# A convolutional attention block on one core: one wait of TensorE hoisted, four convolution centres and three groups of convolution taps placed elsewhere

## The chip, the core and the metric

The kernel runs on one core of a Trainium2 chip. The core's engines are TensorE (PE; its weight loads are listed apart as PEld), VectorE (DVE), ScalarE (ACT), GpSimd (POOL) and SyncE (SP), which here only issues transfers. Each runs its own instruction list in order and meets the others through semaphores. The metric is the device time of one execution in microseconds (us), lower is better.

## The reference

128 images of 384 channels and 14 x 14 pixels (196) go through one block with a residual:

```python
x = x + conv_ref(_gn(x), ...)            # _gn: group norm, 32 groups

q = conv1x1_bn(x, qw, ...)               # 8 heads x 32
k = conv1x1_bn(x, kw, ...)               # 8 heads x 32
v4 = conv1x1_bn(x, vw, ...)              # 8 heads x 128 = 1024 channels
vl = depthwise_3x3(v4) * lv_s + lv_t     # 9 taps per channel
attn = q @ k^T * SCALE + ab[:, BIAS_IDXS]
attn = th1w @ attn + th1b                # mixes the 8 heads
attn = softmax(attn)
attn = th2w @ attn + th2b                # mixes the 8 heads again
o = relu(attn @ v + vl)
out = conv1x1_bn(o, pw, ...)             # 1024 -> 384 channels
```

## The kernel before

The images are worked through in 64 pairs (`PAIRS`). `rounds` writes the step of a pair three times: for the first pair, as the body of a loop over the 62 middle ones, and for the last. The step is written out by hand for each engine, so the order of work is the order of the code, and the semaphores say who waits for whom. In a step of pair t, TensorE does in this order:

1. twelve qkv tiles (`qkv_tile`, helper line 320), which land in turn in the two banks of PSUM tensor `psA`; between them four units of raw scores (line 376);
2. the first third of the projection of the pair before (`project`, also line 320);
3. fourteen logit matmuls (line 431, one for two attention rows, n = 0 to 13) into the four banks of `psL` and `psM`, with the other two thirds of the projection behind n = 3 and n = 7;
4. fourteen "uses", the second mixing of heads (line 451), again over the four banks of `psL` and `psM`. Use 4 and later ones wait on `s_mix_sb`, the count of banks that ScalarE has copied out (line 637): use 4 wants the first copy;
5. eight units u = 0 to 7 of attention times values (line 473), in turn in the two banks of `psA`. Unit u works on channel chunks 2(u // 2) and 2(u // 2) + 1 of image u % 2, with the mixed attention `attn` (it lies in the buffer `qa`) and the values `vt` (in the buffer `shared`). From u = 2 on, a unit waits until VectorE has added the result of unit u - 2 to the convolution (`s_add`, line 822). The next pair's first qkv tile needs the first bank back, and so the add of u = 6.

ScalarE, beside evacuating PSUM, does 28 exps (line 618, one per attention row; they are two instructions each, the exp and the read of its sum), and for each of the eight channel chunks one "centre" (`conv_centre`, line 505): the middle tap of the 3 x 3 convolution with scale and shift, which begins the accumulator `acc` (in the buffer `shared`). The centres of chunks 0 to 3 stand among the qkv tiles. Those of chunks 4 and 5 stand behind exp row 7 and those of 6 and 7 behind row 15, each pair ahead of the evacuation of a third of the projection (`projected`, line 548). After row 27 follow the fourteen copies of the mixed attention (line 637), with two copies of values (line 541) between them, and then the relus (lines 512 and 513).

VectorE owns the other eight taps of each chunk: 64 instructions per pair (`conv`, line 737), taken from one iterator `todo` two chunks at a time, in the order in which `convs(count)` asks for them. The sums stand in PSUM (`psC`); the first tap of a chunk reads the centre from `acc` ("psC<-vpad,par,shared"), the last writes to `acc` ("shared<-vpad,par,psC"). Between the taps it copies scores (line 753), transposes the values (`turn`, line 762), adds bias and takes the row minimum of the logits (line 782), inverts the row sums (lines 797 and 800) and does the adds of line 822. In the loop over u it asks for one tap behind each add, and at u = 6 for all that is left (`convs(64)`), since the add of u = 6 waits for all 64 taps (`s_conv`). The numbers handed to `convs` are 14, then 2, 2, 2, 5 behind the score copies, 3 behind the first `turn`, 3 behind the second, 7 behind logit 7, 2 behind logit 13, 18 behind the second inverse, and 6 times 1: 64, so that nothing is left at u = 6.

GpSimd normalises the next pair, multiplies the mixing weights by the inverse row sums (`mixw`, line 891), adds the residual (line 861), reorders values (line 879) and takes the low halves of the relu outputs (line 872).

Of the kernel before, what the change touches and what calls it, by code (L numbers as in the profile page):

```python
# [43 lines left out]
def build(nc, A, out):  # L44
# [4 lines left out]
    with ExitStack() as ctx:  # L49
# [266 lines left out]
        def _(pe):  # L316
# [64 lines left out]
            def step(t, first, last):  # L381

                if first:
                    pe.wait_ge(s_wlo, 1)
                pe.wait_ge(s_xhi, t + 1)
                pe.wait_ge(s_xlo, t + 1)
                for m in range(2):
                    if not first:
                        pe.wait_ge(s_add, 8 * t - 1 + m)
                    qkv_tile(m, 4 + m).then_inc(s_v_mm, 1)  # L390
                    if first and m == 0:
                        bias_table()
                if first:
                    pe.wait_ge(s_wlo, 2)
                for m in range(4):
                    if m < 2:
                        pe.wait_ge(s_v_sb, VT * t + m + 1)
                    else:
                        pe.wait_ge(s_qk_sb, 4 * t + m - 1)
                    qkv_tile(m, m).then_inc(s_qk_mm, 1)  # L400
                for m in range(2, VT):
                    if m >= 4:
                        pe.wait_ge(s_v_sb, VT * t + m - 1)
                    else:
                        pe.wait_ge(s_qk_sb, 4 * t + m + 1)
                    if first and m == 4:
                        pe.wait_ge(s_wlo, 3)
                    qkv_tile(m, 4 + m).then_inc(s_v_mm, 1)
                    if m < 6:
                        head_scores(t, first, m - 2)  # L410
                if first:
                    pe.wait_ge(s_v_sb, VT)
                else:
                    project(t, 0, True)
                if not last:
                    pe.wait_ge(s_v_sb, VT * (t + 1))
                    pe.wait_ge(s_stat, 4 * (t + 1))
                    group_sums(t + 1)

                for n in range(RES):  # L420
                    img, b0 = n // 7, 2 * (n % 7)
                    if n == 0:
                        pe.wait_ge(s_score_a, 8 * t + 8)
                        pe.wait_ge(s_score_v, 8 * t + 8)
                    if n % 7 == 0:
                        pe.wait_ge(s_moved[2 * img], MOVES * (t + 1))
                    if n % 7 == 3:
                        pe.wait_ge(s_moved[2 * img + 1], MOVES * (t + 1))
                    if n >= 4:
                        pe.wait_ge(s_score, 28 * t + 2 * n - 6)  # L430
                    nc.tensor.matmul(logit_bank(n)[:, 0:2 * PIX], kron1[:, :, :].rearrange("p g i -> p (g i)"),  # L431
                                     by_head[:, img, b0 * PIX:(b0 + 2) * PIX], start=True, stop=True
                                     ).then_inc(s_logit_mm, 1)
                    if n in (3, 7) and not first:
                        if n == 3 and not last:
                            pe.wait_ge(s_gs, t + 2)
                        project(t, n // 4 + 1, True)

                if first:
                    pe.wait_ge(s_ones_in, 16)  # L440
                for use, (img, n) in enumerate(USES):
                    if use < 4:
                        pe.wait_ge(s_score, 28 * t + 22 + 2 * use)
                    else:
                        pe.wait_ge(s_mix_sb, 14 * t + use - 3)
                    pe.wait_ge(s_exp, 28 * t + 14 * img + 2 * n + 2)
                    pe.wait_ge(s_mixw, 8 * t + 4 * img + group(2 * n + 1) + 1)
                    bank = mix_bank(use)[:, 0:4 * HP].rearrange("p (j g b i) -> p j g b i", j=2, g=NH, b=2)
                    for jc in range(2):
                        for b in range(2):  # L450
                            mm = nc.tensor.matmul(bank[:, jc, :, b, :],  # L451
                                                  probs[0:HP + 1, img, 2 * n + b, jc * HALF:(jc + 1) * HALF],
                                                  mixw[0:HP + 1, img, 2 * n + b, :].rearrange("p (g i) -> p g i", g=NH),
                                                  start=True, stop=True)
                    mm.then_inc(s_mix_mm, 1)
                if first:
                    pe.wait_ge(s_wplo, VT)
                else:
                    pe.wait_ge(s_pout, 3 * t)
                if not last:  # L460
                    pe.wait_ge(s_gs, t + 2)

                for u in range(8):
                    n, img = divmod(u, 2)
                    if n == 0:
                        pe.wait_ge(s_vt_sb[img], 2 * (t + 1))
                        pe.wait_ge(s_mix_sb, 14 * t + 7 * img + 7)
                    if u >= 2:
                        pe.wait_ge(s_add, 8 * t + u - 1)
                    for e in range(2):  # L470
                        g = 2 * n + e
                        for jc in range(2):
                            mm = nc.tensor.matmul(psA[:, u % 2, e * PIX:(e + 1) * PIX],  # L473
                                                  vt[0:HALF, img, jc, g * D:(g + 1) * D], attn[:, img, jc, g, :],
                                                  start=(jc == 0), stop=(jc == 1))
                    mm.then_inc(s_av_mm, 1)
# [6 lines left out]
        def _(act):  # L483
# [13 lines left out]
            def conv_centre(t, first, c):  # L497

                act.wait_ge(s_v_sb, VT * t + c + 1)
                if not first and c % 2 == 0:  # L500
                    act.wait_ge(s_olo, 6 * (t - 1) + c + 2) if c < 6 else act.wait_ge(s_olo_v, 2 * t)
                if c >= VT // 2:
                    act.wait_ge(s_logit_mm, 14 * t + c - 2)
                src = vpad[:, c, PITCH + 1:PITCH + 1 + ACC_ROWS * PITCH].rearrange("p (r w) -> p r w", w=PITCH)
                nc.scalar.activation(acc[:, c, :].rearrange("p (r w) -> p r w", w=RES), src[:, :, 0:RES],  # L505
                                     ACT.Identity, bias=l_t[:, c:c + 1], scale=taps[:, c, 4:5]).then_inc(s_conv0, 1)
# [38 lines left out]
            def projected(t, m):  # L545

                act.wait_ge(s_proj_mm, 3 * (t - 1) + m + 1)
                nc.scalar.activation(proj[:, m, :], psA[:, m % 2, 0:COLS], ACT.Identity, bias=p_t[:, m:m + 1],
                                     scale=p_s[:, m:m + 1]).then_inc(s_pout, 1)

            def step(t, first, last):
# [53 lines left out]
                if first:  # L605
                    act.wait_ge(s_wp, 16)
                    nc.scalar.copy(wp_hi[:, :, :], stage_p).then_inc(s_wphi, 1)
                if not first:
                    projected(t, 0)
                if not last:  # L610
# [3 lines left out]
                for n in range(2 * RES):  # L614
                    img, b = divmod(n, RES)
                    act.wait_ge(s_score, 28 * t + n + 1)
                    row = keys(img, b)
                    nc.scalar.activation(row, row, ACT.Exp,  # L618
                                         bias=nmax[:, img, b:b + 1], scale=-1.0,
                                         accum_out=rowsum[:, img, b:b + 1]).then_inc(s_exp, 1)  # L620
                    if n in (7, 15):
                        which = 1 if n == 7 else 2
                        conv_centre(t, first, 2 * which + 2)
                        conv_centre(t, first, 2 * which + 3)
                        if not first:
                            projected(t, which)
                for use, (img, n) in enumerate(USES):
                    act.wait_ge(s_mix_mm, 14 * t + use + 1)
                    if use == 0:
# [24 lines left out]
        def _(dve):  # L654
# [85 lines left out]
            def step(t, first, last):  # L740
# [30 lines left out]
                    dve.wait_ge(s_wlo, CT)  # L771
                for u in range(4):
                    score_copies(u)
                    convs(2 if u < 3 else 5)
                turn(0)
                convs(3)
                for n in range(RES):
# [15 lines left out]
                    if n == 10:  # L793
# [1 line left out]
                        if not first:  # L795
                            dve.wait_ge(s_mixw, 8 * t)
                        nc.vector.reciprocal(rinv[:, 0, :], rowsum[:, 0, :]).then_inc(s_rinv, 1)  # L797
                convs(2)
                dve.wait_ge(s_exp, 28 * t + 28)
                nc.vector.reciprocal(rinv[:, 1, :], rowsum[:, 1, :]).then_inc(s_rinv, 1)  # L800
                convs(18)

                if first:
                    dve.wait_ge(s_wplo, VT)
# [177 lines left out]
```

## Time and profile before

| | |
|---|---|
| median of 3 runs | 4400.64 us (4400.11 to 4400.83) |
| the profiled execution's own time | 4400.64 us |
| its span in the profile | 4398.8 us |
| TensorE matmul / weight load busy | 99% / 89% |
| VectorE / ScalarE / GpSimd busy | 87% / 76% / 38% |
| TensorE clock granted | 0.999 of full speed |

The profile is one execution of the program. The span is the time from the first to the last instruction in the trace. A share of busy time is a mean over the whole span and doesn't say who waits for whom; the views by waits and by time do. The program repeats every 68.2 us or so, once per pair, and the rows further down are mostly of one pair in the middle of the run.

### The profile page before, as it was taken

The page shows a single profiled execution, that of the slowest core. Times are in us where ns is not written, and L with a number is a line of the kernel's source. Part 1 is how long each engine was busy: PE and PEld are TensorE (multiplying, and loading weights), DVE is VectorE, ACT ScalarE, POOL GpSimd, SP SyncE. Part 2 cuts the span into 40 slices and gives each one's busy share as a digit, 9 for nine tenths or more (in the row PEclk, how much of TensorE's full clock was granted, in tenths as well). Part 3 has the DMA queues.
Part 4 walks back from the last instruction along what each step waited for, and adds up shares of the span by engine and source line. Part 5 has one row for each costly group of instructions (what it writes and reads, how often), then busy time and mean ns, then how long its engine had stood idle before and what let it go on. Part 6 is the DMA issues. An engine that isn't in the chain of part 4 may idle for free.

```text
span 4398.8 us, 99947 instructions
## 1 busy us (share of the span) xinstructions
PE 4338.9 (99%) x28802; PEld 3893.0 (89%) x28802; DVE 3825.3 (87%) x9120; ACT 3323.5 (76%) x8252; POOL 1654.1 (38%) x1672
## 2 busy tenths in 40 slices
PE   7999999999999999999999999999999999999999
PEld 6889898898888988989888888898988988989888
DVE  8888888888888888888888888888888888888887
ACT  6777777777777777777777777777777777777776
POOL 3433334333343343333433334333343343333433
PEclk9999999999999999999999999999999999999999
DMA  5554545545556455454554655545545455454553
GB/s 161 163 161 128 173 145 155 166 124 172 148 146 173 127 167 157 132 173 139 159 164 123 174 147 149 171 124 172 151 139 173 133 161 160 129 173 146 154 166 113
DMA packets 448284, 669.84 MB, mean 152 GB/s; under 512 B 23315, under 2 KB 340867, under 8 KB 448261
## 3 DMA queue, kind: packets, MB, share of 16 engines
q1 hardware_dynamic: 448262, 669.57, 52.3%
q8 instruction: 11, 0.18, 0.0%
q14 instruction: 11, 0.09, 0.0%
HBM read 356.15 MB, written 313.33 MB: 152 GB/s over the span
## 4 chain that ended last, share of the span: by engine, by line
PE 78%; issue 11%; DVE 8%; ACT 2%; DVEq 0%; POOL 0%; DMA 0%; ACTq 0%; SPq 0%; POOLq 0%
PE psA L320 48%; PE psA L473 12%; PE psL L431 6%; PE psM L431 6%; DVE psC L737 5%; PE psL L376 5%; ACT probs L618 2%; PE psM L451 2%; DVE probs L782 1%; DVE shared L822 1%; DVE nmax L782 1%; DVE shared L737 1%; PE psM L376 0%; DVEq L731 0%; DVE rinv L797 0%
## 5 line engine op out<-in xcount | busy, mean ns | idle before, releaser
L737 DVE SCALAR_TENSOR_TENSOR psC<-vpad,par,psC 128x406 f32<-128x406 f32 x3072 | 1747.4, 633 | 0.0
L618 ACT ACTIVATE probs<-probs,nmax 112x196 f32<-112x196 f32 x1792 | 795.8, 446 | 108.1 <-DVE nmax L782 108.1
L320 PE MATMUL psA<-x_hi,w_lo 128*128 128x392 f32 x2304 | 824.4, 358 | 5.9 <-DVE x_lo L716 5.9
L320 PE MATMUL psA<-x_hi,w_hi 128*128 128x392 f32 x2304 | 786.6, 341 | 0.0
L320 PE MATMUL psA<-x_lo,w_hi 128*128 128x392 f32 x2304 | 786.5, 341 | 0.0
L473 PE MATMUL psA<-qa,shared 105*128 105x196 f32 x4096 | 707.6, 331 | 23.3 <-DVE shared L822 23.3
L473 PEld LDWEIGHTS psA<-qa,shared 105*128 105x128 f32 x4096 | 675.2, 190 | 42.3 <-DVE shared L822 42.3
L839 POOL TENSOR_TENSOR g_msq<-gs 128x2 f32<-128x2 f32 x63 | 12.6, 199 | 1701.3 <-ACT gs L527 1701.3
L891 POOL TENSOR_TENSOR mixw<-kron,rinv 112x448 f32<-112x448 f32 (+1 forms) x512 | 414.8, 840 | 497.9 <-DVE rinv L797 497.9
L320 PE MATMUL psA<-o_hi,wp_lo 128*128 128x392 f32 x1536 | 562.4, 366 | 0.0
L320 PE MATMUL psA<-o_lo,wp_hi 128*128 128x392 f32 x1536 | 523.9, 341 | 0.0
L320 PE MATMUL psA<-o_hi,wp_hi 128*128 128x392 f32 x1536 | 521.0, 339 | 0.0
L872 POOL TENSOR_TENSOR o_lo<-shared,o_hi 128x392 fp32r<-128x392 f32 x384 | 355.0, 958 | 417.9 <-ACT shared L513 411.4
L320 PEld LDWEIGHTS psA<-x_hi,w_lo 128*128 128x128 f32 x2304 | 433.2, 188 | 72.0 <-ACT vpad L557 49.3
L737 DVE SCALAR_TENSOR_TENSOR psC<-vpad,par,shared 128x406 f32<-128x406 f32 x512 | 373.7, 752 | 118.7 <-ACT shared L505 117.5
L557 ACT ACTIVATE vpad<-psA,par 128x392 f32<-128x392 f32 x512 | 348.6, 681 | 154.7 <-PE psA L320 149.8
L512 ACT ACTIVATE o_hi<-shared 128x392 fp32r<-128x392 f32 x512 | 269.6, 527 | 256.2 <-DVE shared L822 256.2
L451 PEld LDWEIGHTS psM<-mixw,probs 113*105 113x105 f32 x4096 | 412.7, 171 | 49.8 <-DVE nmax L782 47.2
L451 PE MATMUL psM<-mixw,probs 113*105 113x112 f32 x4096 | 439.4, 260 | 10.1 <-POOL mixw L891 1.5
L320 PEld LDWEIGHTS psA<-x_lo,w_hi 128*128 128x128 f32 x2304 | 434.8, 189 | 0.3 <-issue 0.3
L782 DVE CUSTOM_DVE_ANT_0 probs<-psL,bias 112x196 f32<-112x196 f32 x1024 | 329.4, 360 | 121.1 <-PE psL L431 119.1
L320 PEld LDWEIGHTS psA<-x_hi,w_hi 128*128 128x128 f32 x2304 | 432.7, 188 | 0.0
(81 smaller groups left out, 8282.4 us busy)
## 6 DMA issues: line engine op xcount, KB each, us to landing
head_rows<-qa SPq DMA_DIRECT2D x256, 600.2 KB
shared<-head_rows SPq DMA_DIRECT2D x256, 600.2 KB, 5.7
by_key<-qa SPq DMA_DIRECT2D x512, 224.0 KB, 4.3
qa<-by_key SPq DMA_DIRECT2D x128, 448.0 KB, 6.3
qk_room<-by_key SPq DMA_DIRECT2D x128, 448.0 KB, 6.9
xs<-in_x SPq DMA_DIRECT2D x64, 588.0 KB, 3.8
shared<-in_x SPq DMA_DIRECT2D x64, 588.0 KB, 3.8
out<-shared SPq DMA_DIRECT2D x63, 588.0 KB, 3.1
```

Source lines behind the costliest of these rows:

```text
L320: last = nc.tensor.matmul(dst, w, r, start=(begin and n == 0), stop=(end and n == 2))
L376: mm = nc.tensor.matmul(score_bank(r)[0:UNIT, kt * PIX:(kt + 1) * PIX], q[part_, kt, at_:at_ + UNIT], k[part_, kt, img * PIX:(img + 1) * P ...
L431: nc.tensor.matmul(logit_bank(n)[:, 0:2 * PIX], kron1[:, :, :].rearrange("p g i -> p (g i)"), by_head[:, img, b0 * PIX:(b0 + 2) * PIX], st ...
L451: mm = nc.tensor.matmul(bank[:, jc, :, b, :], probs[0:HP + 1, img, 2 * n + b, jc * HALF:(jc + 1) * HALF], mixw[0:HP + 1, img, 2 * n + b, : ...
L473: mm = nc.tensor.matmul(psA[:, u % 2, e * PIX:(e + 1) * PIX], vt[0:HALF, img, jc, g * D:(g + 1) * D], attn[:, img, jc, g, :], start=(jc == ...
L512: nc.scalar.activation(o_hi[:, 2 * n:2 * n + 2, img * PIX:(img + 1) * PIX], a, ACT.Relu).then_inc(s_relu, 1)
L557: nc.scalar.activation(dst[:, :, 0:RES, 0:RES], psA[:, m % 2, 0:COLS].rearrange("p (i r w) -> p i r w", i=2, w=RES), ACT.Identity, bias=qk ...
L618: nc.scalar.activation(row, row, ACT.Exp, bias=nmax[:, img, b:b + 1], scale=-1.0, accum_out=rowsum[:, img, b:b + 1]).then_inc(s_exp, 1)
L737: nc.vector.scalar_tensor_tensor(a if tap == 7 else sums, src, taps[:, c, TAPS[tap]:TAPS[tap] + 1], a if tap == 0 else sums, MUL, ADD).the ...
L782: nc.vector.tensor_tensor_reduce(out=keys(img, b), in0=logit_bank(n)[:, (r % 2) * PIX:(r % 2 + 1) * PIX].rearrange("p (r w) -> p r w", w=RES),
L872: nc.gpsimd.tensor_tensor(o_lo[sl], a, o_hi[sl].bitcast(f32), SUB).then_inc(s_olo, 1)
L891: nc.gpsimd.tensor_tensor(mixw[0:HP, img, b0:b0 + nb, :], k2, rinv[:, img, b0:b0 + nb].unsqueeze(2).broadcast_to([HP, nb, HP]), MUL).then_ ...
```

## The change

On TensorE the waits of unit u = 0 and u = 1 (values and mixed attention of image 0, then of image 1) are put together ahead of unit 0. On ScalarE the four centres of chunks 4 to 7 are no longer in pairs behind exp rows 7 and 15, but one each behind rows 6, 9, 23 and 25. On VectorE the counts handed to `convs` change: 3 for 5 ahead of the first `turn`, 3 for 2 ahead of the second inverse, 17 for 18 behind it. They now sum to 62 with the six single ones, so two taps are left for `convs(64)` at u = 6.

```diff
@@ TensorE, ahead of attention times values
+                for img in range(2):
+                    pe.wait_ge(s_vt_sb[img], 2 * (t + 1))
+                pe.wait_ge(s_mix_sb, 14 * t + 14)
                 for u in range(8):
                     n, img = divmod(u, 2)
-                    if n == 0:
-                        pe.wait_ge(s_vt_sb[img], 2 * (t + 1))
-                        pe.wait_ge(s_mix_sb, 14 * t + 7 * img + 7)
                     if u >= 2:
                         pe.wait_ge(s_add, 8 * t + u - 1)
@@ ScalarE, among the exps
+                CENTRES = {6: 4, 9: 5, 23: 6, 25: 7}
...
-                    if n in (7, 15):
-                        which = 1 if n == 7 else 2
-                        conv_centre(t, first, 2 * which + 2)
-                        conv_centre(t, first, 2 * which + 3)
-                        if not first:
-                            projected(t, which)
+                    if n in CENTRES:
+                        conv_centre(t, first, CENTRES[n])
+                    if n in (7, 15) and not first:
+                        projected(t, n // 8 + 1)
@@ VectorE, in the step
                 for u in range(4):
                     score_copies(u)
-                    convs(2 if u < 3 else 5)
+                    convs(2 if u < 3 else 3)
                 turn(0)
@@
-                convs(2)
+                convs(3)
                 dve.wait_ge(s_exp, 28 * t + 28)
                 nc.vector.reciprocal(rinv[:, 1, :], rowsum[:, 1, :]).then_inc(s_rinv, 1)
-                convs(18)
+                convs(17)
```

What stands in a row on ScalarE, from the first exp to the first copy of the mixed attention, in the step of the first pair (in the other pairs one `projected` more stands behind row 7 and one behind row 15); L618 is the exp and L505 the centre. Before:

```order
L527 COPY gs<-psA 128x4
L618 ACTIVATE probs,rowsum<-probs,nmax 112x14x14 x8
L505 ACTIVATE shared<-vpad,par 128x406 x2
L618 ACTIVATE probs,rowsum<-probs,nmax 112x14x14 x8
L505 ACTIVATE shared<-vpad,par 128x406 x2
L618 ACTIVATE probs,rowsum<-probs,nmax 112x14x14 x12
L637 COPY qa<-psM 105x16x28 x2
```

The same place now (the exp is line 620 of the changed file):

```order
L620 ACTIVATE probs,rowsum<-probs,nmax 112x14x14 x7
L505 ACTIVATE shared<-vpad,par 128x406
L620 ACTIVATE probs,rowsum<-probs,nmax 112x14x14 x3
L505 ACTIVATE shared<-vpad,par 128x406
L620 ACTIVATE probs,rowsum<-probs,nmax 112x14x14 x14
L505 ACTIVATE shared<-vpad,par 128x406
L620 ACTIVATE probs,rowsum<-probs,nmax 112x14x14 x2
L505 ACTIVATE shared<-vpad,par 128x406
L620 ACTIVATE probs,rowsum<-probs,nmax 112x14x14 x2
```

Two centres that stood between rows 15 and 16 now stand among the last five rows, ahead of every copy of the mixed attention.

What stands in a row on TensorE at the start of attention times values (line 473), in the loop over the middle pairs, with the semaphores that each waits on:

```order
-L466 REGISTER_ALU [waits s_gs,s_pout]
-L473 MATMUL psA<-qa,shared 128x196 [waits s_mix_sb,s_vt_sb0]
-L473 MATMUL psA<-qa,shared 128x196 x3
-L467 REGISTER_ALU [waits s_vt_sb1]
+L464 REGISTER_ALU [waits s_gs,s_pout]
+L465 REGISTER_ALU [waits s_vt_sb1,s_vt_sb0]
 L473 MATMUL psA<-qa,shared 128x196 [waits s_mix_sb]
-L473 MATMUL psA<-qa,shared 128x196 x3
+L473 MATMUL psA<-qa,shared 128x196 x7
 L473 MATMUL psA<-qa,shared 128x196 [waits s_add]
```

The first four matmuls (unit 0) used to wait for seven copies, the next four (unit 1) for fourteen; now all eight stand behind the wait for fourteen.

What stands in a row on VectorE at the second inverse (line 800), up to the first add (line 822), in the first pair; before:

```order
L737 SCALAR_TENSOR_TENSOR psC<-vpad,par,psC 128x406 x2
L800 RECIPROCAL rinv<-rowsum 112x14
L737 SCALAR_TENSOR_TENSOR psC<-vpad,par,psC 128x406 x6
L737 SCALAR_TENSOR_TENSOR shared<-vpad,par,psC 128x406 x2
L737 SCALAR_TENSOR_TENSOR psC<-vpad,par,shared 128x406 x2
L737 SCALAR_TENSOR_TENSOR psC<-vpad,par,psC 128x406 x8
L822 TENSOR_TENSOR shared<-psA,shared 128x2x196
```

The same engine now, at the end of the step, from the add of u = 4 to the low halves (line 812):

```order
L822 TENSOR_TENSOR shared<-psA,shared 128x2x196
L737 SCALAR_TENSOR_TENSOR psC<-vpad,par,psC 128x406
L822 TENSOR_TENSOR shared<-psA,shared 128x2x196
L737 SCALAR_TENSOR_TENSOR psC<-vpad,par,psC 128x406
L737 SCALAR_TENSOR_TENSOR shared<-vpad,par,psC 128x406 x2
L822 TENSOR_TENSOR shared<-psA,shared 128x2x196 x2
L812 TENSOR_TENSOR o_lo<-shared,o_hi 128x2x196 x2
```

Before, the taps behind the adds of u = 4 and u = 5 were themselves the two that write to `shared`, and nothing stood between the last of them and the add of u = 6; now both stand ahead of that add, behind one more tap.

## Rows read from the trace of the kernel before

**Rows 1.** The page: busy time by engine, and the chain that ended last
```profile
PE 4338.9 (99%) x28802; PEld 3893.0 (89%) x28802; DVE 3825.3 (87%) x9120; ACT 3323.5 (76%) x8252; POOL 1654.1 (38%) x1672
PE 78%; issue 11%; DVE 8%; ACT 2%; DVEq 0%; POOL 0%; DMA 0%; ACTq 0%; SPq 0%; POOLq 0%
```
**Rows 2.** Waits: engine, line, releaser: us in total, times, longest us
```profile
DVE shared L822 <- PE psA L473: 116.9, 386, 2.1
DVE rinv L800 <- ACT probs L618: 50.9, 64, 1.0
...
PEld psM L451 <- DVE nmax L782: 47.2, 63, 0.9
PEld psA L473 <- DVE shared L822: 42.3, 63, 0.7
```
**Rows 3.** Timeline, ACT, one pair: start us, us, operation, count, [idle before]
```profile
2164.51 0.19 ACT L618 ACTIVATION_READ_ACCUMULATOR probs<-probs,nmax 112x1 f32 x1
2164.61 1.33 ACT L505 ACTIVATE shared<-vpad,par 128x406 f32<-128x406 f32 x2
2166.80 0.68 ACT L548 ACTIVATE proj<-psA,par 128x392 f32<-128x392 f32 x1 [0.86 <-PE psA L320]
...
2171.53 1.33 ACT L505 ACTIVATE shared<-vpad,par 128x406 f32<-128x406 f32 x2
2173.72 0.68 ACT L548 ACTIVATE proj<-psA,par 128x392 f32<-128x392 f32 x1 [0.86 <-PE psA L320]
2174.89 0.46 ACT L618 ACTIVATE probs<-probs,nmax 112x196 f32<-112x196 f32 x1 [0.50 <-DVE nmax L782]
...
2180.12 0.19 ACT L618 ACTIVATION_READ_ACCUMULATOR probs<-probs,nmax 112x1 f32 x1
2180.21 0.93 ACT L637 COPY qa<-psM 105x448 f32<-105x448 f32 x2
2181.05 0.95 ACT L637 COPY qa<-psL 105x448 f32<-105x448 f32 x2
```
**Rows 4.** One centre by itself, among the qkv tiles, ACT
```profile
2144.75 0.74 ACT L505 ACTIVATE shared<-vpad,par 128x406 f32<-128x406 f32 x1
```
**Rows 5.** Timeline, PEld, from use 4 to the next pair's first tile
```profile
2180.80 1.61 PEld L451 LDWEIGHTS psM<-mixw,probs 113*105 113x105 f32 x16
...
2188.46 2.62 PEld L473 LDWEIGHTS psA<-qa,shared 105*128 105x128 f32 x16
2191.76 1.29 PEld L473 LDWEIGHTS psA<-qa,shared 105*128 105x128 f32 x8 [0.67 <-DVE shared L822]
...
2199.66 0.19 PEld L320 LDWEIGHTS psA<-x_hi,w_lo 128*128 128x128 f32 x1
```
**Rows 6.** Timeline, ACT, the last copy of the mixed attention
```profile
2188.76 0.53 ACT L637 COPY qa<-psM 105x448 f32<-105x448 f32 x1 [0.23 <-PE psM L451]
```
**Rows 7.** Timeline, DVE, same pair
```profile
2156.26 2.04 DVE L762 STREAM_TRANSPOSE qa<-vpad 128x1792 f32<-128x1792 f32 x1 [0.49 <-ACT vpad L557]
...
2180.34 0.24 DVE L800 RECIPROCAL rinv<-rowsum 112x14 f32<-112x14 f32 x1 [0.80 <-ACT probs L618]
...
2186.77 4.46 DVE L737 SCALAR_TENSOR_TENSOR psC<-vpad,par,psC 128x406 f32<-128x406 f32 x8
2191.15 0.55 DVE L822 TENSOR_TENSOR shared<-psA,shared 128x392 f32<-128x392 f32 x1
...
2197.44 0.57 DVE L822 TENSOR_TENSOR shared<-psA,shared 128x392 f32<-128x392 f32 x1 [0.21 <-PE psA L473]
2197.92 0.63 DVE L737 SCALAR_TENSOR_TENSOR shared<-vpad,par,psC 128x406 f32<-128x406 f32 x1
2198.76 0.57 DVE L822 TENSOR_TENSOR shared<-psA,shared 128x392 f32<-128x392 f32 x1 [0.22 <-PE psA L473]
```
**Rows 8.** Timeline, the held tap of DVE and GpSimd's operation beside it
```profile
2185.05 1.35 POOL L861 TENSOR_TENSOR shared<-proj,shared 128x392 f32<-128x392 f32 x1
...
2185.45 1.40 DVE L737 SCALAR_TENSOR_TENSOR psC<-vpad,par,shared 128x406 f32<-128x406 f32 x1
```
**Rows 9.** Stretches: length; busy us of PE, PEld, DVE, ACT, POOL; clock, DMA share, GB/s
```profile
8.00:12.00 4.00, 0.00 (x0) 0.00 (x0) 2.93 (x5) 3.44 (x4) 0.72 (x1) 1.00 1.10 355
12.00:20.00 8.00, 6.44 (x21) 5.83 (x22) 7.19 (x16) 2.79 (x3) 0.00 (x0) 1.00 0.71 250
...
2191.76:2199.66 7.90, 7.90 (x48) 7.90 (x49) 6.54 (x12) 6.74 (x14) 6.64 (x6) 1.00 0.36 120
```

## The prediction, made before the changed kernel had run

> **What bounds the kernel now.** I read the page first. TensorE is busy 99% of the span and its weight loads 89%; no other engine is over 87%, and the chain that ended last gives TensorE 78% and VectorE 8% [rows 1]. So almost every microsecond in which TensorE stands still comes out at the end, and an edit elsewhere counts only where it moves one of TensorE's waits. The waits view says how few there are: per pair, 47.2/63 = 0.75 us at the start of the mixing and 42.3/63 = 0.67 us in attention times values, where unit 2 waits for VectorE's first add; the same view has VectorE's second inverse wait for the exps in all 64 pairs, 50.9/64 = 0.80 us each [rows 2]. Then I read one pair by time. All three edits meet between exp row 16 and the next pair's first tile, and there the reader is to see three engines that are nearly level:
> - ScalarE runs from the exp of row 16 (2174.89) without a gap to its first copy of the mixed attention (2180.21) [rows 3]. That copy ends at 2180.21 + 0.53 = 2180.74 (duration of such a copy from [rows 6]), and use 4, which waits for it, loads its first weights at 2180.80 [rows 5]. 0.06 us is what a hand-over takes here: the first add ends at 2191.15 + 0.55 = 2191.70 [rows 7] and unit 2 begins at 2191.76 [rows 5]. So use 4 has no slack behind the last exp.
> - The last copy starts at 2188.76 and ends at 2189.29 [rows 6], but unit 0 starts at 2188.46 [rows 5], since it waits for image 0 alone. The last copy begins 0.30 us after the last use has ended, and is ready 0.89 us after it, with the hand-over.
> - VectorE's last taps ahead of the add start at 2186.77 and the add at 2191.15 [rows 7]. Unit 2 then starts 3.30 us after unit 0, where two units take 2 x 1.317 = 2.63: units 2 to 7 fill 2191.76 to 2199.66 [rows 5], 7.90/6 = 1.317 each. The difference is the 0.67 of [rows 2].
>
> **The change part by part.** All times are those of this pair; the pair then stands for all 64.
>
> *Centres of 4 and 5, behind rows 6 and 9.* They move within a stretch in which ScalarE has room: it idles 0.86 us for each third of the projection and 0.50 us for row 16 [rows 3]. The thirds wait for TensorE anyway, and the first inverse comes after 2176, with row 13 done by 2171. Price 0. VectorE needs centre 5 only behind logit 7.
>
> *Centres of 6 and 7, behind rows 23 and 25.* Before, they were covered by the 0.86 us idle and by TensorE's projection. Now they stand in the run of exps that has no gap. Two in a row take 1.33 us, one 0.74 [rows 3, 4], so each costs 1.33 - 0.74 = 0.59 us between neighbours. The exps end 1.18 us later, and so does the first copy: use 4 starts at 2180.80 + 1.18 = 2181.98. Bounds: 0.59 each if they overlap with their neighbours as they do with each other, 0.74 each if not at all (1.48). I take 1.18, since the read of the exp's sum and the centre start 0.10 us apart (2164.51, 2164.61). Later copies don't wait more: use 8 wants copy 4 and starts four uses (3.06 us) on, and the copies gain on the uses. From use 4 to unit 0 is 2188.46 - 2180.80 = 7.66 us, so the last use ends at 2189.64.
>
> *The hoisted wait.* Unit 0 now waits for the last copy: 2189.64 + 0.89 = 2190.53. What is queued behind it is all of attention times values. Unit 2 follows 2.63 us later, at 2193.16, if VectorE's first add is done by then. An add starts 1.75 us after its unit (unit 5 at 2191.76 + 3 x 1.317 = 2195.71, add 2197.44), so the first add starts at 2192.28 and ends at 2192.83: in time. Unit 2 goes from 2191.76 to 2193.16: **+1.40 us**, of which the two centres are 1.18 and the hoisting 0.89 - 0.67 = 0.22, because the wait at unit 2 goes away.
>
> *VectorE's taps.* Two fewer ahead of the transpose bring nothing: it waits 0.49 us there for ScalarE already [rows 7], and now waits 1.1 us more. The one more ahead of the second inverse takes 4.46 less the last 0.63 over 7 = 0.547 us and fits into its 0.80 us of idle; the inverse itself moves to 2180.34 + 1.18 = 2181.52. Behind it 17 taps instead of 18: the first add would be ready at 2191.15 + 1.18 - 0.55 = 2191.78. That is before 2192.28, so VectorE is no longer the one waited for. Here one tap is held: the row at 2185.45 takes 1.40 us instead of 0.63, and GpSimd's operation beside it ends at 2185.05 + 1.35 = 2186.40 [rows 8]. In the changed kernel that tap comes about 1.7 us later, while GpSimd's work stays where it is, so it may run free; the first add is then ready at 2191.0 and still isn't what unit 0 or 2 waits for. The Trainium skill (SBUF — State Buffer, Who interferes with whom) has the reason for such a hold: a Vector instruction with two SBUF inputs contends with a GpSimd one that reads SBUF. By it the 0.77 us vanish from VectorE's chain, and a reader who counts them as gain would forecast less; the sum above stays, as either value is covered by TensorE's own lateness.
>
> *The two taps left for u = 6.* Before, the add of u = 6 started at 2198.76, when its unit was ready, 1.32 us after the add of u = 5 [rows 7]. Now three taps stand between. The add of u = 5 starts at 2197.44 + 1.40 = 2198.84; the taps at 2199.32 (0.48 later, as before), 2199.87 and 2200.42. The last must end (0.63) before the add, which waits for all 64: 2201.11 with the hand-over. The add ends 0.57 later, and the next pair's first tile, which wants that bank, starts at 2201.74. Unhindered it would start at 2193.16 + 7.90 = 2201.06: **+0.68 us**. Bounds: 0.55 if the last tap needn't be waited out in full, 0.9 if these taps contend with GpSimd's low halves. I take 0.68. Behind the add, the relus and low halves shift with it, and the second tile (1.6 us later) finds its bank free.
>
> **Sum.** 1.40 x 64 + 0.68 x 63 = 89.6 + 42.8 = 132.4 us. The span 4398.8 becomes 4531.2; the profiled execution's own time is 1.84 above its span, which gives 4533.0, and that execution equals the median shown. From the bounds: low (1.40 + 0.55) x 64 = 125, high (1.70 + 0.90) x 64 = 166, so 4525 to 4567 when every step holds. One of the steps may be off by some tenths where engines catch up, so I let the lower end down to 4490.
>
> **The rivals.**
> 1. *The late centres hide after all* (ScalarE catches up before use 4, or use 4 has slack that the profile hides). Then unit 0 starts at 2189.35 and unit 2 at 2191.98, +0.22, and the end of the pair +0.68: 0.90 x 64 = 58, 4458 us. For it: ScalarE is busy only 76%. Against: no gap in [rows 3] from 2174.89 on. 8%.
> 2. *Faster: VectorE's chain was the bound and nothing else moves.* If unit 0 still starts at 2188.46, the first add comes one tap earlier and unit 2 at 2191.21, and if the adds of u = 6 find slack, the gain is 0.55 x 64 = 35 us, 4366 us. It decides where both the last copy and the last exp are less than 0.5 us from hiding. For it: [rows 2] name VectorE as the releaser. Against: the last copy alone is 0.89 us away. 4%.
> 3. *The edits balance*, rival 1 with the u = 6 cost hidden: 0.22 x 64 = 14, near 4410. 3%.
> 4. *TensorE's clock falls in the longer waits.* They grow to 1.2 us at use 4 and 0.9 at unit 0. If the following attention times values then ran at 1.2 GHz instead of 2.4, its 7.90 us would come near twice that, some 7.9 x 64 = 506 us more: about 5040. The trace speaks against it: 4 us without any matmul leave the granted clock at 1.00 before and after [rows 9]. The Trainium skill (TensorE: Matmul & The Clock Gate, Part 1) says that the slow clock is the default and activity releases it, so that idling counts against it; no row read here shows it fallen. 2%.
>
> The forecast itself has 83%. Less than about 0.2% can't be told from no change in this kernel. Faster 4% (rival 2 and a little), the same 3%, slower 93% (forecast, rivals 1 and 4, and part of 3). The range 4490 to 4565 leaves out rivals 1 to 4 and little else.
>
> **What would show it.** In the changed profile: the wait of VectorE's second inverse for the exps goes from 0.80 to 0.80 + 1.18 - 0.55 = 1.43 us per pair (if it stays, the centres hid). The weight loads of line 451 get a wait for the copies of 1.2 us per pair. The wait of line 473 for VectorE (0.67) is gone, and one of about 0.9 us for ScalarE's copy stands in its place. The first qkv tile waits 0.7 us for the add. The pair takes 70.3 us instead of 68.2. A pair under 69 us, or a first tile that doesn't wait, would prove a step wrong.

## The result, and the profile of the changed kernel

| | before | changed |
|---|---|---|
| median | 4400.74 us (4400.11 to 4401.59, 4 runs) | 4530.16 us (4529.63 to 4530.82, 4 runs) |
| ratio, 95% interval | | 1.0294 (1.0276 to 1.0311) |
| span of the profiled execution | 4398.8 us | 4527.8 us |
| TensorE clock granted | 0.999 | 0.999 |

The changed kernel is 2.9% slower: 129.4 us, or 2.02 us for each of the 64 pairs (here and below "per pair" is the difference of two medians over 64).

From the page of the changed kernel, busy time by engine and the chain that ended last, as in [rows 1]:

```profile
PE 4370.6 (97%) x28802; PEld 3901.6 (86%) x28802; DVE 3752.5 (83%) x9120; ACT 3323.2 (73%) x8252; POOL 1636.8 (36%) x1672
PE 89%; ACT 5%; DVE 4%; issue 2%; POOL 0%; DMA 0%; ACTq 0%; DVEq 0%; SPq 0%; POOLq 0%
```

The work is the same and TensorE is busy 97% instead of 99%. ScalarE, 2% of the chain before, is 5% of it now. The waits of the changed kernel (engine, line, releaser: us in total, times, longest us), to be held against [rows 2]:

```profile
DVE qa L762 <- ACT vpad L557: 101.2, 64, 1.6
...
DVE rinv L800 <- ACT probs L620: 94.4, 64, 1.5
...
PEld psM L451 <- ACT qa L637: 71.2, 63, 1.1
...
PEld psA L473 <- ACT qa L637: 49.8, 62, 0.8
...
PEld psM L451 <- DVE nmax L782: 47.1, 63, 0.8
...
PEld psA L320 <- DVE shared L822: 38.9, 63, 0.6
```

The wait of line 473 for VectorE's add (42.3 us before) is gone. Three new ones stand in its place: 71.2/63 = 1.13 us per pair at use 4, 49.8/62 = 0.80 at unit 0, both for ScalarE's copies, and 38.9/63 = 0.62 at the next pair's first tile, for VectorE's add of u = 6. The second inverse waits 94.4/64 = 1.47 us instead of 0.80, and the transpose 101.2/64 = 1.58 instead of 0.49, the room that the two taps left behind.

The same in one pair, weight loads of TensorE from use 0 to the next pair's first tile (start us, us, line, operation, count, idle before):

```profile
2240.20 1.60 PEld L451 LDWEIGHTS psM<-mixw,probs 113*105 113x105 f32 x16 [0.75 <-DVE nmax L782]
...
2244.47 1.60 PEld L451 LDWEIGHTS psM<-mixw,probs 113*105 113x105 f32 x16 [1.13 <-ACT qa L637]
...
2253.01 10.58 PEld L473 LDWEIGHTS psA<-qa,shared 105*128 105x128 f32 x64 [0.80 <-ACT qa L637]
...
2264.20 0.19 PEld L320 LDWEIGHTS psA<-x_hi,w_lo 128*128 128x128 f32 x1 [0.62 <-DVE shared L822]
```

From use 4 to unit 0 it takes 8.54 us, where [rows 5] have 7.66: +0.88. From unit 0 to the next first tile it takes 11.19 us, before 11.20: the 64 loads of attention times values now run through in one row, without the break behind unit 1, and what that gives is lost again at the end. ScalarE in the same pair:

```profile
2240.91 0.71 ACT L505 ACTIVATE shared<-vpad,par 128x406 f32<-128x406 f32 x1
2241.53 0.45 ACT L620 ACTIVATE probs<-probs,nmax 112x196 f32<-112x196 f32 x1
...
2242.41 0.71 ACT L505 ACTIVATE shared<-vpad,par 128x406 f32<-128x406 f32 x1
...
2243.91 0.94 ACT L637 COPY qa<-psM 105x448 f32<-105x448 f32 x2
...
2252.42 0.53 ACT L637 COPY qa<-psM 105x448 f32<-105x448 f32 x1 [0.23 <-PE psM L451]
```

Each late centre stands in the run of exps for 0.62 us (2240.91 to 2241.53). The first copy ends at 2243.91 + 0.53 = 2244.44 and use 4 starts at 2244.47; the last ends at 2252.95 and unit 0 starts at 2253.01. VectorE, from the first taps of chunks 6 and 7 to the add of u = 6:

```profile
2249.07 1.20 DVE L737 SCALAR_TENSOR_TENSOR psC<-vpad,par,shared 128x406 f32<-128x406 f32 x2
2250.18 3.37 DVE L737 SCALAR_TENSOR_TENSOR psC<-vpad,par,psC 128x406 f32<-128x406 f32 x6
2254.74 0.57 DVE L822 TENSOR_TENSOR shared<-psA,shared 128x392 f32<-128x392 f32 x1 [1.19 <-PE psA L473]
...
2261.82 0.64 DVE L737 SCALAR_TENSOR_TENSOR psC<-vpad,par,psC 128x406 f32<-128x406 f32 x1
2262.37 1.18 DVE L737 SCALAR_TENSOR_TENSOR shared<-vpad,par,psC 128x406 f32<-128x406 f32 x2
2263.59 1.04 DVE L822 TENSOR_TENSOR shared<-psA,shared 128x392 f32<-128x392 f32 x2
```

The first taps, 1.20 us for the two, are no longer held (before, one of them took 1.40 alone, [rows 8]). The first add now waits 1.19 us for TensorE, where it waited for nothing. At the end three taps in a row stand ahead of the add at 2263.59, and no wait: VectorE is what is waited for. The chain of the same pair, in order of time, joins the three:

```profile
2241.53 0.98 ACT probs L620 x4
2242.50 0.62 ACT shared L505
2243.12 0.48 ACT probs L620 x3
...
2244.47 1.78 PE psM L451 x16
...
2252.42 0.54 ACT qa L637
2252.97 0.04 issue
2253.01 9.57 PE psA L473 x56
...
2262.92 0.64 DVE shared L737
2263.59 0.58 DVE shared L822
```

### The profile page after: what moved, and what is told of

Same layout as the page of the kernel before. It is cut to its first block, busy times and chain, and to the rows that moved or that the text cites. A ratio compares the mean times of both kernels' runs of the same rounds, so it can differ in the third digit from the quotient of the medians.

```text
span 4527.8 us, 99946 instructions
## 1 busy us (share of the span) xinstructions
PE 4370.6 (97%) x28802; PEld 3901.6 (86%) x28802; DVE 3752.5 (83%) x9120; ACT 3323.2 (73%) x8252; POOL 1636.8 (36%) x1672
## 4 chain that ended last, share of the span: by engine, by line
PE 89%; ACT 5%; DVE 4%; issue 2%; POOL 0%; DMA 0%; ACTq 0%; DVEq 0%; SPq 0%; POOLq 0%
PE psA L320 47%; PE psA L473 13%; PE psM L451 8%; PE psL L431 6%; PE psM L431 5%; PE psL L376 5%; PE psL L451 4%; ACT probs L620 2%; ACT qa L637 1%; DVE probs L782 1%; DVE shared L737 1%; ACT shared L505 1%; DVE shared L822 1%; DVE nmax L782 1%; PE psM L376 0%
## 5 line engine op out<-in xcount | busy, mean ns | idle before, releaser
L737 DVE SCALAR_TENSOR_TENSOR psC<-vpad,par,psC 128x406 f32<-128x406 f32 x3072 | 1765.8, 634 | 0.0
L473 PE MATMUL psA<-qa,shared 105*128 105x196 f32 x4096 | 696.3, 331 | 40.0 <-ACT qa L637 40.0
L473 PEld LDWEIGHTS psA<-qa,shared 105*128 105x128 f32 x4096 | 677.0, 190 | 51.5 <-ACT qa L637 49.8
L451 PEld LDWEIGHTS psM<-mixw,probs 113*105 113x105 f32 x4096 | 412.3, 171 | 121.9 <-ACT qa L637 71.2
L737 DVE SCALAR_TENSOR_TENSOR psC<-vpad,par,shared 128x406 f32<-128x406 f32 x512 | 319.8, 647 | 128.6 <-ACT shared L505 127.2
```

Of the source, the lines that this page charges most:

```text
L451: mm = nc.tensor.matmul(bank[:, jc, :, b, :], probs[0:HP + 1, img, 2 * n + b, jc * HALF:(jc + 1) * HALF], mixw[0:HP + 1, img, 2 * n + b, : ...
L737: nc.vector.scalar_tensor_tensor(a if tap == 7 else sums, src, taps[:, c, TAPS[tap]:TAPS[tap] + 1], a if tap == 0 else sums, MUL, ADD).the ...
```

## The experiments

First each edit alone and each two of the three, then a check on the centres, then four kernels that turn the findings round.

**Only the hoisted wait**

```diff
 # the kernel before, and on TensorE
+ for img in range(2):
+     pe.wait_ge(s_vt_sb[img], 2 * (t + 1))
+ pe.wait_ge(s_mix_sb, 14 * t + 14)
  for u in range(8):
...
```

> The kernel before with only TensorE's waits put together ahead of unit 0. Theory (the three engines are level, so only the wait that ends last counts): unit 0 starts 0.89 us late, at 2189.35 on the clock of the pair read before, and unit 2 at 2191.98 instead of 2191.76, because its 0.67 us wait for VectorE goes. +0.22 us per pair, +14 us, 4415 us. Rival (each edit costs what it delays, wherever it stands): +0.89 per pair, 4458 us.

Measured: 4416.36 us against 4400.72, ratio 1.0036 (1.0022 to 1.005), +0.24 us per pair. The theory (4415) holds; the additive rival (4458) falls.

**Only the centres**

```diff
 # the kernel before, and on ScalarE
+ CENTRES = {6: 4, 9: 5, 23: 6, 25: 7}
- if n in (7, 15): two centres, projected(t, which)
+ if n in CENTRES: conv_centre(t, first, CENTRES[n])
+ if n in (7, 15) and not first: projected(t, n // 8 + 1)
```

> The kernel before with only the four centres moved on ScalarE. Theory: the exps end 1.18 us late, use 4 and unit 0 with them (2189.64), and unit 2 can start at 2192.27. Whether it does hangs on VectorE's first add. If the tap that GpSimd's residual held is now free (0.77 us back), the add is ready at 2191.56: +0.51 us per pair, 4433 us. If it is held as before, the add is ready at 2192.33 and unit 2 starts at 2192.94: +1.18 per pair, 4476 us. Rival (additive): +1.13 per pair, 4473 us. The profile tells the last two apart: by the rival there is no held tap and unit 2 waits for nothing.

Measured: 4436.31 us, ratio 1.0081 (1.0064 to 1.0097), +0.56 us per pair, which is the first of the theory's two cases (4433); the second (4476) and the additive rival (4473) fall. Its timeline on VectorE has the first taps of chunks 6 and 7 free, 1.19 us for two:

```profile
2203.25 1.19 DVE L735 SCALAR_TENSOR_TENSOR psC<-vpad,par,shared 128x406 f32<-128x406 f32 x2
2204.35 4.47 DVE L735 SCALAR_TENSOR_TENSOR psC<-vpad,par,psC 128x406 f32<-128x406 f32 x8
2208.74 0.56 DVE L820 TENSOR_TENSOR shared<-psA,shared 128x392 f32<-128x392 f32 x1
```

So VectorE lost 1.23 us by the late inverse (its wait for the exps is 2.03 us per pair instead of 0.80) and got most of the hold back (from the first of the two taps to the third: 1.10 us here, 1.95 before), and unit 2 no longer waits for VectorE: no wait of line 473 for the adds is left in this kernel.

**Only the taps**

```diff
 # the kernel before, and on VectorE
- convs(2 if u < 3 else 5)
+ convs(2 if u < 3 else 3)
- convs(2)     # ahead of the second inverse
+ convs(3)
- convs(18)    # behind it
+ convs(17)
```

> The kernel before with only VectorE's counts changed. Theory: one tap fewer ahead of the first add, but now both first taps of chunks 6 and 7 fall behind the start of GpSimd's residual, and the first is held to its end: add at 2190.8 instead of 2191.15, unit 2 0.35 us earlier; the add of u = 6 0.68 us late. +0.33 per pair, 4422 us (4409 if the whole 0.55 is gained). Rival (additive, the cost seen at u = 6 in the full change): +0.66 per pair, 4443 us.

Measured: 4399.0 us against 4400.72, ratio 0.9996 (0.9986 to 1.0005): no change, where I had expected +21 us. The u = 6 part came nearly as expected (the first tile waits for line 822 for 38.8 us over 63 pairs, 0.62 each where 0.68 was forecast). The miss is in the first half. The timeline of this kernel on GpSimd and VectorE:

```profile
2184.78 1.02 POOL L861 TENSOR_TENSOR shared<-proj,shared 128x392 f32<-128x392 f32 x1
```
```profile
2185.08 1.71 DVE L737 SCALAR_TENSOR_TENSOR psC<-vpad,par,shared 128x406 f32<-128x406 f32 x2
2186.71 3.37 DVE L737 SCALAR_TENSOR_TENSOR psC<-vpad,par,psC 128x406 f32<-128x406 f32 x6
2190.00 0.55 DVE L822 TENSOR_TENSOR shared<-psA,shared 128x392 f32<-128x392 f32 x1
```

Counted from the start of the second inverse (2180.05; before 2180.34), the add comes after 9.95 us instead of 10.81: 0.86 earlier, not 0.35. A tap is still held, but for less, and that is because I had taken GpSimd's operation at 1.35 us from [rows 8]. That 1.35 was itself a held one. All 192 operations of line 861 (shortest, median and longest in ns), in the kernel before and in this one:

```profile
L861 POOL TENSOR_TENSOR shared<-proj,shared x192: 1008/1019/1362, 121.5 to 4395.3; 128x392 f32<-128x392 f32 x192
```
```profile
L861 POOL TENSOR_TENSOR shared<-proj,shared x192: 1009/1017/1033, 122.5 to 4393.5; 128x392 f32<-128x392 f32 x192
```

Before, the first of the two taps (from 2184.82) was running when GpSimd's operation began (2185.05) and drew it out from 1.02 to 1.35 us, and then it held the second tap. With the taps 0.55 us later, GpSimd's starts first and is done in 1.02 us. VectorE's whole 0.67 us lateness at unit 2 is gone, and it pays for the 0.6 at the end of the pair.

**Centres and taps, without the hoisting**

```diff
 # the changed kernel, and on TensorE
- for img in range(2): pe.wait_ge(s_vt_sb[img], ...)
- pe.wait_ge(s_mix_sb, 14 * t + 14)
+ if n == 0:
+     pe.wait_ge(s_vt_sb[img], 2 * (t + 1))
+     pe.wait_ge(s_mix_sb, 14 * t + 7 * img + 7)
```

> The changed kernel with only TensorE's waits put back (centres and taps as changed). Theory: unit 0 starts at 2189.64, unit 2 at 2192.27 to 2192.40, and u = 6 costs 0.68: +1.19 to +1.32 us per pair, 4477 to 4485 us. So in the full change the hoisting is worth 0.7 to 0.9 us per pair (4530 less this), though alone 0.22. Rival (additive): the hoisting is worth 0.22 here too, 4516 us.

Measured: 4474.44 us, ratio 1.0167 (1.015 to 1.0184), +1.15 us per pair, just under the 4477 to 4485 us expected; with the u = 6 term at 0.60 instead of 0.68 the theory would give 4472 to 4480. The hoisting, 0.24 alone, is worth 0.87 in the full change, so the additive rival falls here too.

**Hoisting and taps, without the centres**

```diff
 # the changed kernel, and on ScalarE
- the four centres behind exp rows 6, 9, 23, 25
+ two behind row 7 and two behind row 15, as before
```

> The changed kernel with only the four centres put back in pairs behind rows 7 and 15. Theory: unit 2 0.22 us late, u = 6 0.68: +0.90 us per pair against the kernel before, 4458 us. Rival (the hoisting is the main cost and the centres hide): it stays above 4500 us.

Measured: 4454.6 us against 4401.42, ratio 1.0121 (1.0104 to 1.0138), +0.83 us per pair, 3 us under the theory and far from the rival's 4500, which is out.

**Hoisting and centres, without the taps**

```diff
 # the changed kernel, and on VectorE
- counts 3 | 3 | 17, two taps left for u = 6
+ counts 5 | 2 | 18, none left
```

> The changed kernel with only VectorE's counts put back. Theory: +1.40 us per pair from centres and hoisting, nothing at u = 6, 4490 us; the wait of the next pair's first tile for the add is gone. Rival (VectorE's chain, one tap longer here, is again what unit 2 waits for): over 4500 us, and the wait of line 473 for line 822 is back.

Measured: 4492.24 us, ratio 1.0206 (1.0189 to 1.0223), +1.42 us per pair, as the theory has it. The rival falls: the time is under 4500 us, and there is no wait of line 473 for VectorE's adds.

**Only the centres of 6 and 7 put back**

```diff
 # the changed kernel, and on ScalarE
- CENTRES = {6: 4, 9: 5, 23: 6, 25: 7}
+ CENTRES = {6: (4,), 9: (5,), 15: (6, 7)}
```

> The changed kernel, but centres 6 and 7 both behind row 15 again; 4 and 5 stay apart behind rows 6 and 9. Theory: the centres of 4 and 5 are covered by ScalarE's idle at the projection, so this equals the changed kernel with all four put back, +0.90 us per pair, 4458 us. Rival (a centre among exps costs 0.59 us wherever it stands): between 4495 and 4530 us.

Measured: 4454.63 us, ratio 1.0121 (1.0104 to 1.0138), within 0.03 us of the kernel with all four put back. The centres of 4 and 5 cost nothing; 6 and 7 cost all of it.

### What the eight corners say together

| edits | us per pair, measured | 0.86 h + 1.18 c + 0.60 t - 0.62 |
|---|---|---|
| h (hoisting) | +0.24 | +0.24 |
| c (centres) | +0.56 | +0.56 |
| t (taps) | -0.03 | -0.02 |
| c, t | +1.15 | +1.16 |
| h, t | +0.83 | +0.84 |
| h, c | +1.42 | +1.42 |
| h, c, t (the change) | +2.02 | +2.02 |

The eight corners are the kernel before and the seven combinations of the three edits. Each of h, c and t is 1 where the edit is made, else 0, and the four numbers are fitted to the seven rows, so they describe and don't prove. But each has its row: 1.18 is the delay of the last exp, 0.86 the late last copy (0.88 by the timeline), 0.60 the add of u = 6 (a gap of 0.62), and 0.62 VectorE's old lateness at unit 2 (0.67 by the waits), which any one of the edits covers or removes and which can be had only once. With none of the edits made the 0.62 isn't subtracted either. That is why each edit looks cheap alone: 0.24 + 0.56 - 0.03 = 0.77, where the three together cost 2.02.

### The other way round

**One more tap in each place where VectorE idles**

```diff
 # the kernel before, and on VectorE
- convs(3)     # behind the first transpose
+ convs(4)
- convs(3)     # behind the second transpose
+ convs(4)
- convs(2)     # ahead of the second inverse
+ convs(3)
- convs(18)
+ convs(15)
```

> The kernel before with only VectorE's counts changed, another way: one more tap in each of the three places where VectorE idles (behind the first transpose 0.72 us, behind the second 0.72, ahead of the second inverse 0.80), three fewer behind the second inverse (15), none left at u = 6. Theory: the first add is ready at 2191.15 - 3 x 0.547 = 2189.5 (2190.3 with the held tap), so the 0.67 us wait of unit 2 goes: -43 us, 4358 us. Rival: the added taps delay the reading of the logits and with it the exps; no gain, 4400 us or more.

Measured: 4362.39 us against 4401.42, ratio 0.9912 (0.9895 to 0.9928), 0.61 us less per pair; no wait of line 473 for VectorE is left. That is 4 us short of what I expected. One row looked like the cause, a first tap of chunk 4 beside GpSimd's residual:

```profile
2149.05 1.50 DVE L737 SCALAR_TENSOR_TENSOR psC<-vpad,par,shared 128x406 f32<-128x406 f32 x1
```

**The same with that tap elsewhere**

```diff
- counts 4 | 4 | 3 | 15 of the kernel above
+ counts 4 | 3 | 4 | 15
```

> The kernel before with only the counts 2, 2, 2, 5 | 4 | 3 | 7 | 4 | 15. In the run with the other counts (4362 us) a first tap of chunk 4, which reads two inputs from SBUF, came beside GpSimd's residual, took 1.50 us instead of 0.65 and made VectorE late at a logit. Theory: that costs the 0.06 us per pair that were missing there; here the tap stands elsewhere and the whole 0.67 us is gained, 4358 us. Rival: the hold was covered, and what is missing is missing here too, 4362 us.

Measured: 4361.38 us against 4400.81, ratio 0.991 (0.9894 to 0.9927). The rival holds: the missing 4 us are missing here too, so the held tap was covered. What the missing 0.06 us per pair are stays open. From unit 0 to the next first tile this kernel takes 10.56 us (2170.93 to 2181.49), where the kernel before took 11.20: 0.64, while the gap in the weight loads was 0.67.

**These counts, and the first inverse three logits earlier**

```diff
 # the kernel above, and on VectorE
- if n == 10:   # first inverse
+ if n == 7:
```

> The same without the early copies: only the counts and the first inverse behind logit 7. Theory: use 0 starts 0.69 us earlier, but use 4 still waits for the first copy behind the last exp, so the 0.69 us come back as a wait of line 451 for ScalarE: no gain over the counts alone, 4358 us. Rival (VectorE and GpSimd gate the mixing, not ScalarE): 4314 us.

Measured: 4358.89 us, ratio 0.9904 (0.9888 to 0.9921), 2.5 us less than the counts alone, which the runs can't tell from nothing. The rival (4314) falls. As expected the mixing starts earlier, and use 4 then waits for ScalarE:

```profile
2161.46 1.60 PEld L451 LDWEIGHTS psM<-mixw,probs 113*105 113x105 f32 x16 [0.25 <-ACT qa L637]
```

The wait is 0.25 us and not 0.69, though: the gain to be handed back was smaller than I had read.

**These, and two copies ahead of the last two exps**

```diff
 # the kernel above, and on ScalarE
  for n in range(2 * RES):
      ... exp of row n ...
+     if n == 25:
+         mixed(t, 0)     # the copy of line 637 for uses 0 and 1
+         mixed(t, 1)
- copies of uses 0 to 13, values behind uses 3 and 6
+ copies of uses 2 to 13, values behind uses 4 and 7
```

> The kernel before with VectorE's counts 2, 2, 2, 5 | 4 | 3 | 7 | 4 | 15 (one more tap behind the first transpose, two more ahead of the second inverse, three fewer behind it), the first inverse behind logit 7 instead of 10, and ScalarE's copies of uses 0 and 1 ahead of the last two exps. Theory (ScalarE's run of exps gates use 4): with the copies drawn ahead, use 4 no longer waits for the last exp, the mixing starts 0.69 us earlier because its weights are ready, and nothing takes it back: (0.69 + 0.67) x 64 = 87 us less, 4314 us. Rival: the mixing weights of image 1 (GpSimd, behind the second inverse, now 0.85 us later) take the place: 4340 us or more.

Measured: 4338.95 us against 4400.81, ratio 0.9859 (0.9843 to 0.9876): 1.4% faster than the kernel before and the best version of this case. The gain is 0.97 us per pair instead of 1.36, so the theory (4314) missed, and by the number alone the rival (4340 or more) was nearer. The rival's mechanism isn't in the trace, though: no recurring wait of TensorE for the mixing weights. The timeline of the weight loads (two lines) and a stretch of one pair (length; busy us of PE, PEld, DVE, ACT, POOL; clock; DMA share, GB/s) show where it stands:

```profile
2148.79 0.17 PEld L451 LDWEIGHTS psM<-mixw,probs 113*105 113x105 f32 x1 [0.15 <-DVE nmax L789]
2149.12 1.51 PEld L451 LDWEIGHTS psM<-mixw,probs 113*105 113x105 f32 x15 [0.16 <-issue]
```
```profile
2000.00:2067.20 67.20, 67.20 (x452) 60.89 (x451) 59.05 (x143) 51.87 (x130) 26.21 (x27) 1.00 0.53 155
```

Within the stretch the row of matmuls has no idle time left. The 0.69 us that I expected at the start of the mixing were the gap of 0.75 in the weight loads; the matmuls of the kernel before tell otherwise. Its page has for the uses in the banks of `psM`, to which use 0 belongs (total busy us, mean ns | idle before):

```profile
L451 PE MATMUL psM<-mixw,probs 113*105 113x112 f32 x4096 | 439.4, 260 | 10.1 <-POOL mixw L891 1.5
```

10.1 us over 64 pairs: by this row the array stood 0.16 us there. The last logits' matmuls, which end later than their loads, filled the rest. By the medians this start was worth 0.97 - 0.61 = 0.36 us, between the two readings. The weight loads of both kernels give the same when the loads behind the gap are counted too: the gap shrank from 0.75 to 0.15 us, but the loads of uses 0 and 1 now take 1.77 us (2148.79 to 2150.56) instead of 1.52, and 0.60 - 0.25 is 0.35.

## Why the prediction came out as it did

- **What bounds the kernel**: held. Each of the places named ([rows 2], the copy 0.06 us ahead of use 4, the last copy 0.89 us behind the last use) took part in one of the runs. The pair takes 70.20 us (2240.20 to 2310.40, where the next use 0 starts) instead of 68.2; 70.3 was forecast.
- **Centres of 4 and 5 free**: shown, the run with only 6 and 7 put back equals the one with all four put back.
- **Centres of 6 and 7, +1.18 us**: the first copy comes 3.71 us after use 0 instead of 2.47 (2243.91 - 2240.20; 2180.21 - 2177.74), +1.24, and use 4 is 4.27 us after use 0 instead of 3.06, +1.21; by the medians 1.18 to 1.19 (two kernels that differ in them alone, wherever at least one other edit is made too).
- **Hoisted wait, +0.89 - 0.67**: use 4 to unit 0 grew by 0.88, and the wait for the add is gone. The split "hoisting 0.22" holds only next to the kernel before; in the full change it is worth 0.87, because the 0.67 had already gone to the centres.
- **Taps**: VectorE wasn't waited for at unit 2; its inverse waits 1.47 us where 1.43 was forecast, and its first add stands ready 1.19 us before TensorE lets it start, where the forecast with a free tap was 2192.28 - 2191.0 = 1.28. The held tap ran free, and counting or not counting its 0.77 us made no difference to the full change, as said. What was not seen is that GpSimd's 1.35 us was drawn out by VectorE in turn; that step was wrong in the run of the taps alone.
- **u = 6, +0.68 us**: the path was as forecast, the add waits for the last tap (it ends at 2263.55, the add starts at 2263.59). The size was not: a gap of 0.62 us in the weight loads, by the medians 0.60. The term was 0.06 to 0.08 too large. After such a wait the first loads follow faster (from the first tile to the next use 0 it is 46.19 us instead of 46.26), so part of the gap isn't lost.
- **Sum**: 132.4 us forecast, 129.4 measured. The u = 6 term is 4.2 us short of its 42.8 (38.6, the full change less the kernel without the taps), and the two other edits are 1.2 us over their 89.6 (90.8). Two slips in the working moved nothing: an add starts 1.73 us after its unit, not 1.75, and rival 3's 14 us lead to 4415, not 4410.
- **The clock**: 0.999 in both. From 80 to 4500 us of the changed kernel's span the granted clock is 1.00 throughout. Waits up to 1.13 us cost their own length and nothing more; rival 4 is out. But the prediction's reason against it doesn't hold. In the stretch from 12 to 20 us, which [rows 9] give at 1.00, matmuls of 128x392 take 0.53 us or more up to 18.23 and 0.34 from 19.06 on, so that 1.00 doesn't show full speed. And the first pair of the same trace shows the clock fallen. Four matmuls of line 431 before and after the longest wait there, and the stretch of 57 to 60 us as in [rows 9] (clock 0.50):

```profile
51.28 1.57 PE L431 MATMUL psL<-shared,kron 112*112 112x392 f32 x4 [1.48 <-DVE nmax L782]
...
58.82 2.95 PE L431 MATMUL psL<-shared,kron 112*112 112x392 f32 x4 [4.65 <-DVE nmax L782]
```
```profile
57.00:60.00 3.00, 1.18 (x2) 0.76 (x3) 3.00 (x17) 1.48 (x7) 2.81 (x3) 0.50 0.93 270
```

  After several waits and one of 4.65 us the same four matmuls take 2.95 us instead of 1.57, at 1.2 GHz instead of 2.4. The changed kernel's first pair has the same clock (0.50 from 60 to 65 us). So the outcome bears out the small chance given to rival 4, but not the reason given for it.
- **The other rivals**: rival 1 is out by the profile, rivals 2 and 3 by the time.

## What to carry to other kernels

Where several engines are nearly level, look up for each moved instruction the wait that ends last at its new place: a centre that is free in one gap of ScalarE costs its full 0.6 us in a run of exps without gap. A slack can be spent once: three edits that cost 0.24, 0.56 and -0.03 us per pair alone cost 2.02 together, so edits tested one by one don't add up. And a list of where an engine idles is worth using in the other direction: three taps moved into VectorE's idle places, an inverse put earlier and two copies drawn ahead of the last exps gave 1.4%.

## What the runs showed of the hardware

- VectorE and GpSimd hold each other in both directions. A tap with two inputs from SBUF took 1.40 us instead of 0.65 beside GpSimd's residual, and that residual 1.35 instead of 1.02 where the tap had begun first; with GpSimd first, only the tap was late. Taps that read the sum from PSUM, and so have one input from SBUF, were not held: the longest of 512 that write to `shared` took 0.635 us in the kernel before, and two of them ran from 2247.97 in 1.18 us beside the residual at 2247.56 in the changed one. The Trainium skill (SBUF — State Buffer, Who interferes with whom) says that the order of issue, and not the shape of the operations, decides which of the two blocks. The traces agree: moving the tap by 0.55 us turned the order round and gave 0.31 us on top of the tap.
- A gap between weight loads is not yet a gap of TensorE. 0.75 us in the loads was 0.16 in the matmuls at the start of the mixing and worth 0.36 when all but 0.15 of it was removed, while 0.67 in the loads at unit 2 was worth 0.61 to 0.64. The Trainium skill (Perfetto Trace Analysis, Per-engine timelines) adds that the end of a matmul in a profile is an estimate from the instruction's size and the SBUF delay, so the view by matmuls has an error of its own; no run here shows how large it is.
